# Second batch routed in halves, its and the third batch's scatters moved one batch earlier

## What was changed

Batch 1 is routed in halves as batch 2 is, so there are six rounds instead of five. Its first half is picked during batch 2's first maxima and gets its slots after the eleventh maximum; the second half's slots come before the low parts of the next batch. Batch 1's 16 scatters are issued half in batch 2 and half in batch 3 (before: five at batch 2's end, eleven in batch 3); batch 2's first eight are issued in batch 3 (before: all after attention), eight after it. Batch 1's two `split_h2` go from VectorE to GpSimd. The removed order of GpSimd's work is left out below, as it stands in the kernel above.

```diff
--- before.py
+++ after.py
@@ -87,8 +87,9 @@
-        ROUNDS = [(b * BT + half * TU, b * BT + half * TU + TU) if b == B - 2 else (b * BT, (b + 1) * BT)
-                  for b in range(B) for half in range(2 if b == B - 2 else 1)]
+        IN_HALVES = (1, 2)
+        ROUNDS = [(b * BT + half * TU, b * BT + half * TU + TU) if b in IN_HALVES else (b * BT, (b + 1) * BT)
+                  for b in range(B) for half in range(2 if b in IN_HALVES else 1)]
         ROUNDS_BY = [sum(stop <= (b + 1) * BT for _, stop in ROUNDS) for b in range(B)]
@@ -730,7 +731,7 @@
                 if u >= 2:
                     pool.wait_ge(h2hi_made, u - 1)
                 if u >= 4:
-                    pool.wait_ge(gap_made, u // 2 - 1)
+                    pool.wait_ge(gap_made, ROUNDS_BY[u // 2 - 2])
                 pool.tensor_tensor(mine, var2[:, u % 2, :], minus_half[:, 0:TU], ALU.pow).then_inc(ln2_rstd, 1)
                 pool.wait_ge(ln2_rstd, u + 1)
                 pool.wait_ge(ln2_mean, u + 1)
@@ -776,85 +777,84 @@
                     pool.wait_ge(slots_made, 4 * r)
                 pool.tensor_tensor(gate2[:, mine], euler[:, mine], gap[:, mine], ALU.pow).then_inc(gate_exp, 1)
...
+            def split_h2(u):
+                b = u // 2
+                pool.wait_ge(h2hi_made, u + 1)
+                part = stage[:, b % 2, (u % 2) * TU:(u % 2 + 1) * TU, :].bitcast(F16)
+                pool.tensor_tensor(part[:, :, D:2 * D], h2[:, :, :], part[:, :, 0:D], ALU.subtract).then_inc(h2lo_made, 1)
             SCATTERS = K * BT
...
+            def dispatch_beside_exps(b, first, of, exps):
+                for i, n in enumerate(exps):
+                    pool.wait_ge(exp_made, exp_at(of, n))
+                    dispatch(b, first + i)
+            def dispatch_beside_maxima(b, first, of, maxima):
+                for i, n in enumerate(maxima):
+                    pool.wait_ge(max_made, maxed_at(of, n))
+                    dispatch(b, first + i)
             for u in range(4):
                 scale(u)
...
+            pool.wait_ge(peak_made, 1)
+            pool.partition_all_reduce(peaks[:, :], peak[:, :], P, RMAX).then_inc(peaks_made, 1)
+            scale(4)
+            scale(5)
+            scale_ln2(0)
+            for i in range(3):
+                low_part(i)
+            scale_ln2(1)
+            for i in range(3, EMPTY_PIECES):
+                low_part(i)
+            clear_empty()
+            for half in range(2):
+                store_empty(half)
+            gate_powers(0)
+            dispatch_beside_exps(0, 0, 1, (11, 12))
+            scale(6)
+            scale(7)
+            scale_ln2(2)
+            dispatch_beside_exps(0, 2, 1, (13, 14, 15))
+            dispatch_beside_maxima(0, 5, 2, (0, 2, 4))
+            gate_powers(1)
+            dispatch_beside_exps(0, 8, 2, (0,))
+            split_h2(2)
+            dispatch_beside_exps(0, 9, 2, (1, 2, 3))
+            scale_ln2(3)
+            dispatch_beside_exps(0, 12, 2, (4, 5, 6, 7))
+            split_h2(3)
+            dispatch_beside_exps(1, 0, 2, (8, 9))
+            gate_powers(2)
+            dispatch_beside_exps(1, 2, 2, range(10, 16))
+            dispatch_beside_maxima(1, 8, 3, (0,))
+            scale_ln2(4)
+            dispatch_beside_maxima(1, 9, 3, (2, 4, 6))
+            gate_powers(3)
+            dispatch_beside_exps(1, 12, 3, range(4))
+            scale_ln2(5)
+            dispatch_beside_exps(2, 0, 3, range(4, 8))
+            for i in range(EMPTY_PIECES, PIECES):
+                low_part(i)
+            gate_powers(4)
+            dispatch_beside_exps(2, 4, 3, range(8, 12))
+            for i in range(8, 10):
+                dispatch(2, i)
+            scale_ln2(6)
+            for i in range(10, 13):
+                dispatch(2, i)
+            scale_ln2(7)
+            for i in range(13, SCATTERS):
+                dispatch(2, i)
+            gate_powers(5)
             LAST_SCATTERS = {6: range(0, 8), 7: range(8, SCATTERS)}
@@ -1191,13 +1191,13 @@
                 attend(b, 0)
                 pe.wait_ge(max_made, maxed_at(b, 9))
                 shift_scores(3)
-                if b == B - 1:
+                if b >= 2:
                     pe.wait_ge(exp_made, exp_at(b, 1))
                     rank_round(ROUNDS_BY[b - 1] - 2)
                 attend(b, 1)
                 pe.wait_ge(exp_made, exp_at(b, 1))
-                if b == B - 1:
+                if b >= 2:
                     pe.wait_ge(ranks_kept, ROUNDS_BY[b - 1] - 1)
                 score(b, 11)
                 shift_scores(4)
@@ -1588,11 +1588,11 @@
                         take_stats2(2 * b - 2)
                     if b >= 1 and n == 1:
                         take_moments2(2 * b - 2)
-                    if b == B - 1 and 1 <= n < 5:
+                    if b >= 2 and 1 <= n < 5:
                         if n == 1:
                             early = picks(ROUNDS_BY[b - 1] - 2)
                         steps(early, (2, 3, 3, 5)[n - 1])
-                    if b == B - 1 and n == 5:
+                    if b >= 2 and n == 5:
                         find_gap(ROUNDS_BY[b - 1] - 2)
                     if b == B - 1 and n >= 2:
                         steps(first_table, (2, 2, 2, 2, 4, 20)[n - 2])
@@ -1613,10 +1613,11 @@
                     find_peaks(0)
                 row_max(b, 10)
                 if b >= 1:
-                    if b == B - 1:
+                    if b >= 2:
                         keep_ranks(ROUNDS_BY[b - 1] - 2)
                         find_slots(ROUNDS_BY[b - 1] - 2)
-                    split_h2(2 * b - 2)
+                    if b != 2:
+                        split_h2(2 * b - 2)
                     take_stats2(2 * b - 1)
                 else:
                     find_peaks(1)
@@ -1657,14 +1658,14 @@
                 add_attention(2 * b)
                 for r in (0, 1):
                     shift_again(b, r)
-                if b == B - 1:
+                if b >= 2:
                     find_slots(ROUNDS_BY[b - 1] - 1)
                 if b == B - 2:
-                    dve.wait_ge(ranks_kept, 2)
+                    dve.wait_ge(ranks_kept, ROUNDS_BY[1])
                     steps(first_table, 3)
                 if b + 1 < B:
-                    if b >= 1:
+                    if b == 1:
                         split_h2(2 * b - 1)
                     low_parts(2 * b + 2)
                 if b == B - 2:
@@ -1677,8 +1678,8 @@
                     low_parts(2 * b + 3)
                 if b == 0:
                     find_scales()
-                if 1 <= b < B - 1:
-                    find_slots(b - 1)
+                if b == 1:
+                    find_slots(0)
                 if b + 2 < B:
                     take_stats(2 * b + 4)
                 if b + 1 < B:
```

More of the change, by code:

```diff
@@ L777, in gate_powers @@
                 pool.tensor_tensor(gate2[:, mine], euler[:, mine], gap[:, mine], ALU.pow).then_inc(gate_exp, 1)
-            PACE_OWN = (11, 12, 13, 14, 15)
-            PACE_MAX = (0, 2, 4)
-            PACE_NEXT = (0, 1, 2, 3, 4, 5, 6, 7)
-            SCATTERS = K * BT
[L786 to L804, removed]
+            def split_h2(u):
[3 more added lines that the diff above has]
+                pool.tensor_tensor(part[:, :, D:2 * D], h2[:, :, :], part[:, :, 0:D], ALU.subtract).then_inc(h2lo_made, 1)
@@ L806, in _ @@
+            SCATTERS = K * BT
+            def dispatch_beside_exps(b, first, of, exps):
[6 more added lines that the diff above has]
+                    dispatch(b, first + i)
             for u in range(4):
                 scale(u)
[L808 to L814, removed]
-                if b == B - 1:
-                    dispatch_max(b - 2)
-                    gate_powers(ROUNDS_BY[b - 1] - 2)
-                    dispatch_next(b - 2, 0)
-                if b >= 1:
[L820 to L830, removed]
-                if b == B - 1:
[L832 to L857, removed]
+            pool.wait_ge(peak_made, 1)
+            pool.partition_all_reduce(peaks[:, :], peak[:, :], P, RMAX).then_inc(peaks_made, 1)
```

## The program it belongs to

```python
def attn(x, w_lhs, w_rhs):                      # x: layernorm of the input
    scores = einsum('nsd,ntd->nst', x * w_lhs, x * w_rhs)
    return einsum('nst,ntd->nsd', softmax(scores, axis=2), x)

def ffn(x, router_w, w_fc, b_fc, w_proj, b_proj):
    logits = xf @ router_w.T
    topk_probs, topk_idx = top_k(softmax(logits), 2)
    topk_probs = topk_probs / sum(topk_probs)
    combine = zeros((N, E)).at[arange(N)[:, None], topk_idx].add(topk_probs)
    h = gelu_new(einsum('nc,ech->neh', xf, w_fc) + b_fc)
    out = einsum('neh,ehc->nec', h, w_proj) + b_proj
    return einsum('nec,ne->nc', out, combine)

x = x + attn(layernorm(x), w_lhs, w_rhs)
x = x + ffn(layernorm(x), router_w, w_fc, b_fc, w_proj, b_proj)
```

## The kernel as it stood

| what | us |
|---|---|
| median of 3 runs | 339.54 (339.06 to 339.96) |
| profiled execution, its own time | 339.82 |
| its span in the trace | 338.1 |
| PE busy | 285.2 (84%) |
| DVE busy | 221.1 (65%) |
| ACT busy | 194.5 (58%) |
| POOL busy | 185.6 (55%) |
| first turn of maxima (L1079) in batches 1, 2, 3, start | 60.06, 98.25, 139.57 |
| first turn of an expert tile (L1262), start | 168.90 |
| last scatter of batch 2 (L768), start | 188.20 |
| start to start of two scatters in a row | 1.27 |
| DVE idle before it reads the router's products in batch 3 (L1361) | 0.89 |

### One profiled run, no edit

The page is one execution under the profiler, slowest core; times in us unless marked ns, Lnnn a source line. Parts: engine busy times, 40 slices in busy tenths (PEclk is TensorE's granted clock), DMA queues, the critical chain, the costliest instruction groups (busy, mean ns, idle before and its releaser), DMA issues.

```text
span 338.1 us, 7888 instructions
## 1 busy us (share of the span) xinstructions
PE 285.2 (84%) x2206; PEld 251.1 (74%) x2207; DVE 221.1 (65%) x890; ACT 194.5 (58%) x392; POOL 185.6 (55%) x247
## 2 busy tenths in 40 slices
PE   8989998889979997599979599999999999995000
PEld 3569896678858886388968489999999999995000
DVE  4668779697888789677989539744444454544055
ACT  3537485776267642475688556777776776761000
POOL 8012007082478706648877877777777755557300
PEclk9999999999999999789999989999999999999555
DMA  6940000003001000101421252153333232111398
GB/s 209 422 181 1 0 3 0 2 1 130 16 24 59 33 2 24 41 32 35 121 82 43 66 144 66 58 144 105 104 89 96 86 88 62 35 49 47 90 353 333
DMA packets 16948, 29.37 MB, mean 87 GB/s; under 512 B 3760, under 2 KB 12848, under 8 KB 16656
## 3 DMA queue, kind: packets, MB, share of 16 engines
q1 hardware_dynamic: 12080, 18.40, 17.3%
q0 software_dynamic: 4832, 10.53, 9.4%
HBM read 16.30 MB, written 12.62 MB: 86 GB/s over the span
## 4 chain that ended last, share of the span: by engine, by line
PE 55%; DVE 16%; issue 10%; POOL 9%; DMA 6%; ACT 2%; SPq 1%; POOLq 1%; DVEq 0%; ACTq 0%
PE av_ps L1295 17%; PE av_ps L1094 10%; DVE neg_piece L1402 6%; PE sc_ps L1274 5%; POOL slots L768 4%; PE sc_ps L1275 4%; PE sc_ps L1276 4%; DMA raw_proj<-results 4%; PE bank L1262 2%; POOL results L867 1%; PE bank L1083 1%; PE bank L1079 1%; PE sc_ps L1083 1%; PE bank L1070 1%; PE bank L1072 1%
## 5 line engine op out<-in xcount | busy, mean ns | idle before, releaser
L867 POOL DMA_INDIRECT results<-prob,result_row x78 | 74.9, 960 | 31.7 <-issue 12.8
L768 POOL DMA_INDIRECT slots<-stage,slot x64 | 63.4, 991 | 42.7 <-DVE stage L1562 19.7
L1011 ACT ACTIVATE raw_fc<-sc_ps,bfc,scale_down 128x256 f32<-128x256 f32 x156 | 75.2, 570 | 2.1 <-PE sc_ps L1276 2.1
L1295 PE MATMUL av_ps<-raw_proj,raw_fc 128*128 x624 | 76.1, 276 | 0.1
L1295 PEld LDWEIGHTS av_ps<-raw_proj,raw_fc 128*128 128x128 f32 x624 | 72.8, 192 | 0.9 <-issue 0.3
L1094 PE MATMUL av_ps<-h_all,prob 128*128 128x137 f32 x512 | 72.2, 285 | 0.4 <-DVE lg_part L1433 0.4
L1094 PEld LDWEIGHTS av_ps<-h_all,prob 128*128 128x128 f32 x512 | 66.4, 190 | 4.1 <-DVE res L1430 1.9
L1731 DVE TENSOR_TENSOR h_all<-av_ps,bpr 128x256 f32<-128x256 f32 x39 | 16.6, 424 | 52.2 <-PE sc_ps L1276 49.5
L1274 PE MATMUL sc_ps<-h_all,wfc_hi 128*128 128x256 f16 x156 | 43.2, 277 | 1.4 <-ACT raw_fc L1011 1.4
L1003 ACT ACTIVATE h_all<-bank 128x512 f16<-128x512 f16 x39 | 23.2, 597 | 35.3 <-PE sc_ps L1276 33.9
L1276 PE MATMUL sc_ps<-h_all,wfc_lo 128*128 128x256 f16 x156 | 43.1, 277 | 0.0
(11 more groups left out here) (177 smaller groups left out, 527.9 us busy)
## 6 DMA issues: line engine op xcount, KB each, us to landing
slots_in<-slots SPq DMA_DIRECT2D x39, 132.0 KB, 2.3
raw_fc<-in_w_fc_dram SPq DMA_DIRECT2D x1, 2048.0 KB, 10.8
raw_proj<-in_w_proj_dram SPq DMA_DIRECT2D x1, 2048.0 KB, 15.2
raw_fc<-results SPq DMA_DIRECT2D x2, 1024.0 KB, 6.9
raw_proj<-results SPq DMA_DIRECT2D x2, 1024.0 KB, 11.3
out_dram<-res SPq DMA_DIRECT2D x4, 512.0 KB, 5.1
res<-in_x_dram SPq DMA_DIRECT2D x3, 512.0 KB, 5.6
results<-prob,result_row POOLq DMA_INDIRECT x78, 2.2
```

The source lines that it names most:

```text
L768: pool.indirect_dma_start(out=slots[:, :], out_offset=bass.IndirectOffsetOnAxis(ap=slot[:, n, k:k + 1], axis=0), in_=stage[:, b % 2, t, :] ...
L867: pool.indirect_dma_start(out=results[:, :], out_offset=bass.IndirectOffsetOnAxis(ap=result_row[a][:, h:h + 1], axis=0), in_=gated[a][h], ...
L1011: ins = act.activation(hid[:, a % NH, c, :], up_ps(a, c), ACT.Gelu_apprx_tanh, bias=bfc[:, e, c:c + 1], scale=scale_down[:, 0:1])
L1295: mm = pe.matmul(o, hid[:, a % NH, c, s], wpr[:, e, c, :], start=(c == 0 and h == 0), stop=(c == HC - 1), skip_group_check=True)
```

## Forecast, written ahead of the run

Two places were taken to matter: VectorE work in attention over batch 2 and GpSimd's scatters before the ninth expert tile. Cost 4.4 us against gain 5.5 us made it 1.1 us faster: 338.7 us, range 336.2 to 341.8.

## Measured

Slower: a run takes 1.2% more time than it did.

The changed kernel takes 343.24 us (median of 9 runs, 342.39 to 348.38) against 339.57 us (10 runs, 338.63 to 339.96): the ratio is 1.0124 with a 95% interval of 1.009 to 1.0159. The profiled execution took 342.8 us.

A forecast was written before the change was run, and what follows sets the result against it.

The forecast's parts named there:

- The gain at tile 8: Start of the ninth expert tile: eight fewer scatters ahead remove 3.88 us of TensorE idle and 1.6 us after it, together 5.5 us.
- The step behind it: GpSimd's queue: with eight fewer scatters ahead, 1.27 us apart, batch 2's last starts some 10 us before its 188.20 us.
- the fourth batch's scatters should come forward as much as TensorE does, so no new wait for tile 16: GpSimd's scatters before tile 16: they move earlier as much as TensorE does, so no new wait arises there.
- The price in attention: Attention over batch 2: work added to VectorE costs 3.2, 0.3 and 0.9 us, sum 4.4 us.
- Picks and gap among batch 2's first eight maxima: Batch 2's first eight row maxima on busy VectorE: thirteen routing operations cost 2.9 us, with the gap 3.2 us.
- Ranks and slots of the first half at the tenth maximum: Tenth maximum: 1.8 us, less 0.6 for the split sent to GpSimd; waits absorb most, leaving 0.3 us.
- Slots of the second half ahead of the low parts: Ahead of the low parts TensorE waits for: 1.5 us less 0.6 for another split, 0.9 us of cost.
- Half clock in batch 2: Strongest way to slower: longer wait for batch 2's maxima halves TensorE's clock, costing 2 to 3 us, ending near 341.2 us.
- the forecast's sum: Whole kernel: 4.4 us of cost in attention against 5.5 us gained at tile 8, so 1.1 us faster.

## Review

### Why the prediction was wrong

The main cause: the changed kernel makes TensorE wait for expert tile 16, which gives back most of what the earlier scatters gain at tile 8; that is 3.1 of the 4.5 us between the forecast (338.7 us) and the measured time (343.24 us). The rest is routing batch 1 in halves, which costs attention more than the forecast allowed. With the wait at tile 16 taken out of the changed kernel, by issuing all scatters of the fourth batch (batch 3) at GpSimd's tile step 5 and not at steps 6 and 7, it took 340.10 us instead of 343.24 us; the same edit in the kernel before moved nothing (339.34 against 339.58 us). With the halving alone, and the scatters as before, the kernel took 345.55 us against 339.41 us, with the first expert tile 4.5 us late.

**The gain at tile 8 was right in kind and near in size.** The forecast was that eight fewer scatters in GpSimd's queue remove 3.88 us of TensorE's idle before tile 8 and 1.6 us of half clock behind it, 5.5 us. The idle is gone, and from the first tile's turn to that of tile 9 TensorE takes 23.63 us instead of 29.63 us. Between halving alone (345.55 us) and the whole change with the wait at tile 16 removed (340.10 us) lie 5.45 us; both route in halves and neither waits over 0.3 us at tile 16, and they differ in the order of the scatters and in who makes the splits. With the splits on VectorE in both it is 4.5 us (345.55 against 341.04 us). The step behind it was wrong in size, though: the last scatter of batch 2 was to start 10 us earlier and started 2.3 us earlier (185.86 against 188.20 us). Of the eight scatters only four left the stretch behind the low parts of the last weights, and GpSimd came to these 3.8 us later, as attention was late. Counted from the low parts the last scatter came 6.1 us sooner, which was still more than the 3.88 us.

**The step that failed: "the fourth batch's scatters should come forward as much as TensorE does, so no new wait for tile 16".** TensorE did come forward, by 1.15 us at the turn of tile 15 (217.29 against 218.44 us). The scatters did not: their last one started at 217.18 us, against 216.45 us before, and the load of tile 16 was issued 1.36 us later. There was no slack to take that up, as the kernel before turned tile 16 just when its load had landed, 2.13 us behind its issue. The forecast took GpSimd's queue for a chain of its own, from which eight entries are cut. It was one only as long as GpSimd was behind. With the queue shorter, GpSimd ran into another limit: the give-backs of tiles 0 and 1, which stand ahead of batch 3's scatters and wait for TensorE's tiles 4 and 5, set their start. From there 16 scatters and the two that give back tile 2, 1.27 us apart, the landing and the load take longer than TensorE's way to tile 16. It waited 2.43 us and then ran 4.79 us at a mean clock of 0.64, about 1.7 us more. By the median the wait cost 3.1 us.

**The price in attention was too small, above all in one term, and half clock was not in its sum.** Forecast 4.4 us, measured 4.84 us at the first tile. The nearness is luck of the clock: between batch 3's two turns of maxima the trace of the kernel before has 1.2 us more of half clock's cost (18.67 against 17.46 us). Against an execution of the kernel before in which that stretch took 17.43 us, with the first tile turned at 167.75 us, it is 6.0 us. By terms, which add up to the 6.25 us by which the turn of the next batch's rows is late:

- Picks and gap among batch 2's first eight maxima: forecast 3.2 us, measured 2.58 us at the turn of the maxima. Right in kind, as VectorE had nothing free there.
- Ranks and slots of the first half at the tenth maximum: forecast 0.3 us. At full clock 16.15 us lie between batch 2's two turns of maxima (in the kernel with the fourth batch's scatters early) against 15.61 before, 0.5 us.
- Slots of the second half ahead of the low parts: forecast 0.9 us, measured 2.1 us (8.93 against 6.80 us from the second turn of maxima to the turn of the rows), and moving them behind the low parts takes 2.65 us off (8.93 to 6.28 us). The forecast counted the operations and left out a wait inside them: they need the gate powers, which GpSimd makes behind its scatters, and VectorE stood 1.06 us for them with the low parts and TensorE behind it. With the halving alone, and GpSimd's scatters in the old order, VectorE did not wait there, and the same stretch took 8.27 us, 1.5 us more than before. The splits taken off VectorE saved less than the 0.6 us counted here for one and the 0.6 us at the tenth maximum: with both back on VectorE the turn behind the low parts came 0.65 us later in all (126.61 against 125.96 us, both at full clock until then).
- Half clock in batch 2: named as the way to the other side. It came, in the profiled execution from about 101.5 to 105 us, and cost about 1.0 us at the next turn, less than the 2 to 3 us forecast. It is not in every execution, but in three in which the clock stayed full there it fell some 25 us later, at the turn of the rows; in the kernel with the fourth batch's scatters early that cost about 1.6 us until batch 3's first maxima (20.30 against 18.70 us).

VectorE's wait for GpSimd in the timeline after:

```profile
122.79 0.17 DVE L1550 CAST slot<-slot_f 128x8 int32<-128x8 f32 x1
124.02 0.17 DVE L1552 TENSOR_SCALAR gate_sum<-gate 128x4 f32<-128x4 f32 x1 [1.06 <-POOL gate L778]
```

With both losses undone, scatters early and slots late, the kernel took 338.51 us against 339.58 us, a ratio of 0.993 (0.9897 to 0.9962) to the kernel before. So the idea pays a little once its two side effects are gone. That the medians are 1.1 us apart, like the forecast's sum, is no proof of its terms, which came out otherwise as said above. What is left of the price in that trace is 3.3 us at the first tile (172.24 against 168.90 us): 2.6 us at the first turn of maxima, 1.5 us more at the second, with 1.0 us of half clock in it, and 0.5 us given back at the turn of the rows and 0.2 us behind it. Whether the gate powers made ahead of the scatters would do as well as the slots put late was not tried.

### What to carry to other kernels

When a queue is shortened, ask what paces it once it is no longer behind: here it was the consumer itself, through entries standing ahead of the next wanted ones, so the next wait in line took over 3.1 us of a gain of 5.5 us. Ask too how much slack that next wait had: no idle in the trace is not the same as room, and here there was none. Moving a step of one engine ahead of work that others need moves its waits there too, so read what it waits for and where the producer stands in its own queue, not only its busy time. And a reordering that looks like a loss is worth following landmark by landmark: two lines moved turned 343.24 us into 338.51 us.

### What the runs showed of the hardware

**A small VectorE instruction can stand until a GpSimd instruction ends.** While GpSimd split 128x512 (1.17 us), VectorE's sum of two small tiles in SBUF took 1.17 us and ended with it, where it takes 0.18 us:

```profile
106.09 1.17 POOL L785 TENSOR_TENSOR stage<-h,stage 128x512 f16<-128x512 f32 x1
```

```profile
106.15 1.17 DVE L1440 TENSOR_TENSOR lg<-lg_part,x_logits 128x32 f32<-128x32 f32 x1
```

Two small products (L1345) took 1.83 us, against 0.27 us, and ended at 119.69 us with the second split (118.42 to 119.59 us). The split itself took 1.17 us whether VectorE was held beside it or not. The Trainium skill, "SBUF — State Buffer", section "Who interferes with whom", says that a VectorE instruction with two SBUF inputs contends with a GpSimd instruction that reads SBUF; these rows agree. It cost little here: with the splits back on VectorE the kernel took 344.58 us against 343.24 us.

**Half clock is not the same in each execution.** After much the same idle of TensorE the granted clock falls or not, and stays at 0.50, the 1.2 GHz level, for different lengths: about 7 us in batch 3 before the change, about 3.5 us after it. That gave back 1.2 us between batch 3's two turns of maxima (18.67 to 17.46 us), which no part of the change explains: the kernel before with only the fourth batch's scatters early has 17.43 us there. After an idle of 2.24 to 2.28 us in batch 2 the clock fell in three traces of kernels that route in halves and stayed full in three. In the kernel with slots late, ten runs spread over 334.46 to 339.61 us, the fastest at a mean granted clock of 0.959 and the slowest at 0.939. The Trainium skill, "TensorE: Matmul & The Clock Gate", section "What's actually happening", has the throttled state as the default, which activity releases; the clock behind the idle at tiles 8 and 16 agrees with it, 0.52 and 0.64 on average until it rose.
